# Writing B before TensorE's side work, and convolution fills three units apart, in a two-layer selective-scan kernel

**Trace summary.** How to read it: one execution, slowest core, us unless ns; L and a number is a source line. 1 busy time by engine, 2 the same in 40 slices (tenths; PEclk the granted TensorE clock), 3 DMA queues, 4 the chain that set the end, 5 groups by cost and what they waited for, 6 DMA issues and landing times.

```text
span 2627.7 us, 35043 instructions
## 1 busy us (share of the span) xinstructions
PE 2049.6 (78%) x10936; PEld 1477.7 (56%) x10936; DVE 2263.1 (86%) x2395; ACT 1353.3 (52%) x2210; POOL 1576.7 (60%) x740
## 2 busy tenths in 40 slices
PE   4777878868787887878688796877978868778786
PEld 2455646555564555555466565656656556565565
DVE  3398989898998989899989979789798897988997
ACT  1555453644545364545447455474564745646453
POOL 0256656565656556475757657576575664765676
PEclk8888887988788787988699898898988988879798
DMA  2133434343343434343365645555556554564675
GB/s 70 55 118 104 147 110 137 114 133 126 117 131 100 143 113 136 115 131 124 124 202 191 195 158 183 186 188 190 169 178 195 183 181 157 190 197 158 198 228 160
DMA packets 189127, 396.34 MB, mean 151 GB/s; under 512 B 20800, under 2 KB 105088, under 8 KB 188928
## 3 DMA queue, kind: packets, MB, share of 16 engines
q1 hardware_dynamic: 183136, 384.90, 45.6%
q0 software_dynamic: 4096, 8.40, 1.0%
q10 hardware_dynamic: 1696, 0.60, 0.1%
HBM read 370.36 MB, written 23.46 MB: 150 GB/s over the span
## 4 chain that ended last, share of the span: by engine, by line
PE 30%; issue 26%; DVE 25%; POOL 11%; ACT 4%; DMA 2%; SPq 1%; DVEq 1%; POOLq 0%; ACTq 0%
DVE hs L896 9%; DVE b_ps L888 9%; PE side_ps L463 7%; POOL weighted L903 6%; PE y_ps L860 5%; PE b_ps L842 3%; PE side_ps L373 2%; PE side_ps L499 2%; POOL sorted_x L416 2%; PE side_ps L360 1%; PE side_ps L456 1%; PE side_ps L470 1%; PE side_ps L509 1%; POOL dt L922 1%; POOL sp_t L919 1%
## 5 line engine op out<-in xcount | busy, mean ns | idle before, releaser
L903 POOL TENSOR_TENSOR weighted<-hs,c_sb 128x1024 f32<-128x1024 f32 x512 | 1208.8, 2362 | 909.4 <-DVE hs L896 896.4
L896 DVE TENSOR_TENSOR_SCAN hs<-decay,b_ps 128x1024 f32<-128x1024 f32 x512 | 1168.4, 2282 | 43.6 <-POOL weighted L903 7.8
L888 DVE TENSOR_TENSOR b_ps<-u,b_ps 128x1024 f32<-128x1024 f32 x512 | 620.5, 1212 | 211.6 <-PE b_ps L842 207.3
L876 ACT ACTIVATE decay<-dt,A 128x1024 f32<-128x1024 f32 x512 | 582.6, 1143 | 120.2 <-DVE hs L896 119.9
L860 PE MATMUL y_ps<-ident,weighted 128*128 128x128 f32 x4096 | 623.2, 303 | 7.3 <-POOL weighted L903 5.7
L860 PEld LDWEIGHTS y_ps<-ident,weighted 128*128 128x128 f32 x4096 | 559.1, 159 | 105.2 <-issue 34.7
L842 PE MATMUL b_ps<-parts,spread 96*128 96x512 bf16 x1024 | 353.7, 431 | 194.9 <-DVE hs L896 187.6
L842 PEld LDWEIGHTS b_ps<-parts,spread 96*128 96x128 bf16 x1024 | 98.4, 110 | 357.5 <-DVE hs L896 231.3
L463 PE MATMUL side_ps<-xnT,conv_mm 128*128 128x512 f32 x512 | 244.9, 624 | 1.8 <-ACT probs L562 0.4
L373 PE MATMUL side_ps<-block_xT,expert 128*128 128x128 f32 x960 | 148.0, 304 | 23.2 <-ACT block_xT L388 16.6
L463 PEld LDWEIGHTS side_ps<-xnT,conv_mm 128*128 128x128 f32 x512 | 97.8, 201 | 106.7 <-issue 102.0
(11 more groups left out here) (168 smaller groups left out, 2738.9 us busy)
## 6 DMA issues: line engine op xcount, KB each, us to landing
c_sb<-c_rows SPq DMA_DIRECT2D x512, 512.0 KB, 3.8
expert<-in_experts SPq DMA_DIRECT2D x120, 578.0 KB, 4.6
block_x<-sorted_x SPq DMA_DIRECT2D x120, 64.0 KB, 3.4
sorted_y<-block_y SPq DMA_DIRECT2D x120, 64.0 KB, 3.5
x_tok<-in_x SPq DMA_DIRECT2D x8, 512.0 KB, 5.5
x_back<-in_x SPq DMA_DIRECT2D x8, 512.0 KB, 5.9
x<-x_back SPq DMA_DIRECT2D x8, 512.0 KB, 4.1
x_tok<-x SPq DMA_DIRECT2D x8, 512.0 KB, 7.0
```

Of the source, the lines that this page charges most:

```text
L876: act.activation(decay[ka % 4][:, :], dt[p if own else 1 - p][:, c, :], ACT.Exp, scale=A[layer][:, c, n:n + 1]).then_inc(decay_ready, 1)
L888: dve.tensor_tensor(b_ps[k % 2][:, :], u[:, c, :], b_ps[k % 2][:, :], ALU.mult).then_inc(inject_ready, 1)
L896: dve.tensor_tensor_scan(hs[k % 2][:, :], decay[k % 4][:, :], b_ps[k % 2][:, :], 0.0, ALU.mult, ALU.add)\
L903: pool.tensor_tensor(weighted[k % 4][:, :], hs[k % 2][:, :], c_sb[k % 4][:, :], ALU.mult)\
```

**Starting point.**

| | before |
|---|---|
| time, median of 3 (lowest to highest) | 2627.82 us (2624.93 to 2635.23) |
| the profiled execution: time / span | 2629.54 / 2627.7 us |
| mean granted TensorE clock, share of full speed | 0.859 |
| busy: TensorE matmul / weight load | 2049.6 us (78%) / 1477.7 us (56%) |
| busy: VectorE / ScalarE / GpSimd | 2263.1 us (86%) / 1353.3 us (52%) / 1576.7 us (60%) |
| 16 DMA engines, mean over the span | 151 GB/s |

**Task.**

```python
def layer(x, l):                              # x: 8 x 1024 x 128
    xn = layernorm(x)
    xl = silu(conv4(xn @ W_in) + conv_b)      # 256 channels, 4 taps
    z = silu(xn @ W_gate)
    dt = softplus(...)                        # 256 channels; layer 1 clips it to 1e-4 .. 10
    B, C = xl @ W_B, xl @ W_C                 # 16 states each
    for t: h = exp(dt_t * A) * h + dt_t * x_t * B_t;  y_t = sum over states of h * C_t
    out = ((y + xl * D) * z) @ W_out          # layer 0; layer 1 has no D, and a layernorm ahead of W_out
    return x + out * silu(ffn_l(xn))
```

**Modification.** TensorE's queue for unit k becomes: the output projection, the scores (layer 0), the logits and ranks (layer 1), which VectorE reads itself; then B of unit k+1; then the rest of the side work, and y. The four convolution fills (x00 to x11) move from units 8 to 11 to units 7, 10, 13 and 16; z from 13 to 17; the scores from 14 to 8; the x and B/C projections, dt, softplus and u to later units (in layer 1 dt now goes ahead of the B/C projection); the scatter from 15 to 14, the store of the second layer's result from 17 to 20. The order within the two side banks' table follows. ScalarE reads the turned scores after the silu instead of before it.

```diff
 
 
         FRONT = [
-            [(6, "tr0", 0), (6, "tr1", 1), (7, "logits", 0), (8, "x00", 0), (9, "x01", 1), (10, "x10", 0), (11, "x11", 1),
-             (13, "z0", 0), (13, "z1", 1), (13, "z2", 0), (13, "z3", 1)]
-            + [(14 + 2 * j, f"score{j}", 0) for j in range(TILES)]
-            + [(15, "proj0", 0), (17, "proj1", 0), (19, "dt00", 0), (19, "dt01", 0), (21, "dt10", 0), (21, "dt11", 0)]
-            + [(15 + 2 * j, f"turn{j}", 1) for j in range(TILES)] + [(16 + 2 * j, f"values{j}", 1) for j in range(TILES)],
-            [(6, "tr0", 1), (6, "tr1", 0), (7, "logits", 0), (8, "x00", 1), (9, "x01", 1), (10, "x10", 1), (11, "x11", 1),
-             (12, "ranks", 1), (13, "z0", 1), (13, "z1", 0), (13, "z2", 1), (13, "z3", 0),
-             (15, "proj0", 1), (17, "proj1", 1), (19, "dt00", 1), (19, "dt01", 0), (21, "dt10", 1), (21, "dt11", 0)],
+            [(6, "tr0", 0), (6, "tr1", 1), (7, "logits", 1), (7, "x00", 0), (10, "x01", 1), (13, "x10", 0), (16, "x11", 1),
+             (17, "z0", 0), (17, "z1", 1), (17, "z2", 0), (17, "z3", 1), (19, "proj0", 0), (20, "proj1", 1),
+             (21, "dt00", 0), (21, "dt01", 0), (23, "dt10", 0), (23, "dt11", 0)]
+            + [(8 + 2 * j, f"score{j}", 0) for j in range(TILES)]
+            + [(9 + 2 * j, f"turn{j}", 1) for j in range(TILES)] + [(10 + 2 * j, f"values{j}", 1) for j in range(TILES)],
+            [(6, "tr0", 1), (6, "tr1", 0), (7, "logits", 0), (7, "x00", 1), (10, "x01", 1), (12, "ranks", 1), (13, "x10", 1),
+             (16, "x11", 1), (17, "z0", 1), (17, "z1", 0), (17, "z2", 1), (17, "z3", 0),
+             (18, "dt00", 1), (19, "dt01", 1), (20, "dt10", 1), (21, "dt11", 1), (22, "proj0", 1), (23, "proj1", 1)],
         ]
         BACK = [
...
-            U = [(k, 0, n, j) for k, n, j in (BLOCK if layer_at(like) == 1 else [])] \
-                + [(k, 1, n, j) for k, n, j in (BACK[b] if b is not None else [])] \
-                + [(k, 3 if n[:4] in ("turn", "valu") else 2, n, j) for k, n, j in (FRONT[f] if f is not None else [])]
+            U = [(k, 1, n, j) for k, n, j in (BLOCK if layer_at(like) == 1 else [])] \
+                + [(k, 0 if n[:3] == "out" else 2, n, j) for k, n, j in (BACK[b] if b is not None else [])] \
+                + [(k, 0 if n[:4] in ("scor", "rank") or (f == 1 and n == "logits") else 4 if n[:4] in ("turn", "valu") else 3, n, j)
+                   for k, n, j in (FRONT[f] if f is not None else [])]
 
             return [(n, j) for k, _, n, j in sorted(U, key=lambda v: (v[0], v[1]))]
...
         S_LOAD, S_STATS, S_RSTD, S_NORM, S_TURN = 0, 1, 3, 5, 6
-        S_X, S_LOGITS, S_GATE, S_Z = 8, 7, 7, 13
-        S_PROJ, S_REST, S_SP, S_U = 15, 18, 19, 25
-        S_FFN, S_RANKS, S_OUT, S_YT = 14, 12, (4, 5), 3
+        S_X, S_LOGITS, S_GATE, S_Z = (7, 10, 13, 16), 7, 7, 17
+        S_PROJ, S_DT, S_E, S_U = (19, 22), (((21, 21), (23, 23)), ((18, 19), (20, 21))), ((22, 24), (20, 22)), 27
+        S_FFN, S_RANKS, S_OUT, S_YT = 8, 12, (4, 5), 3
 
         def sp_front(sp, B, layer, s, g, q, k):
             if k == S_LOAD:
                 sp_load_x(sp, layer, s, g)
-            if k == S_PROJ + 3:
+            if k == S_PROJ[layer] + 2:
                 r = RANK if layer == 0 else 0
                 sp.wait_ge(rows_ready, 2 * g + 2)
                 sp.dma_start(c_dram[q], proj_rows[r + NS:r + 2 * NS, :]).then_inc(c_stored, 16)
...
+        def pe_back_first(pe, B, layer, p, k):
+            for n in range(2):
+                if k == S_OUT[layer] + (n if layer == 0 else 0):
+                    if n == 0:
+                        taken(pe, B, "yT2")
+                        taken(pe, B, "yT3")
...
+        def pe_front_first(pe, B, layer, s, k):
+            if layer == 1:
+                pe_logits(pe, B, layer, k)
+            if layer == 0 and k >= S_FFN:
+                j, odd = divmod(k - S_FFN, 2)
+                if not odd and j < TILES:
+                    bank, done = fill(pe, B, f"score{j}")
+                    pe.matmul(bank[:, :], xnT[:, TAPS + j * P:TAPS + (j + 1) * P], keys[:, :], start=True, stop=True).then_inc(done, 1)
+            if layer == 1 and k == S_RANKS:
...
 
             def body(g, like):
                 for k in range(UNITS):
+                    if like >= 1:
+                        pe_back_first(pe, (g, like), layer_at(like - 1), (like - 1) % 2, k)
+                    if like + 1 < 2 * SEQS:
+                        layer, s = local(g + 1, like + 1)
+                        pe_front_first(pe, (g, like), layer, s, k)
+                    pe_b(pe, g, k, like % 2)
                     if layer_at(like) == 1:
                         pe_blocks(pe, (g, like), g - SEQS, k)
                     if like >= 1:
-                        layer, s = local(g - 1, like - 1)
-                        pe_back(pe, (g, like), layer, s, g - 1, (like - 1) % 2, k)
+                        pe_back(pe, (g, like), g - 1, (like - 1) % 2, k)
                     if like + 1 < 2 * SEQS:
                         layer, s = local(g + 1, like + 1)
                         pe_front(pe, (g, like), layer, s, g + 1, (like + 1) % 2, k)
-                    pe_b(pe, g, k, like % 2)
                     if layer_at(like + 1) == 0:
                         pe_turn(pe, (g, like), k)
...
                         mm = pe.transpose(bank[:, j * P:(j + 1) * P], xn[:, 4 * n + j, :], ident[:, :])
                     mm.then_inc(done, 1)
             w = in_w if layer == 0 else side_w
-            if k == S_LOGITS:
-                taken(pe, B, "tr0")
-                taken(pe, B, "tr1")
-                bank, done = fill(pe, B, "logits")
-                v, n = ((sel_w, E0), (gate_w, E1))[layer]
-                for j in range(TILES):
-                    mm = pe.matmul(bank[:, n * j:n * j + n], xnT[:, TAPS + j * P:TAPS + (j + 1) * P], v[:, :], start=True, stop=True)
-                mm.then_inc(done, 1)
-            if S_X <= k < S_X + 4:
-                c, t = divmod(k - S_X, 2)
+            if layer == 0:
+                pe_logits(pe, B, layer, k)
+            if k in S_X:
+                c, t = divmod(S_X.index(k), 2)
                 bank, done = fill(pe, B, f"x{c}{t}")
                 for tap in range(TAPS):
...
                 bank, done = take(act, B, "logits")
                 act.activation(probs[:, :, 0:E0], bank[:, 0:TILES * E0].rearrange("p (j e) -> p j e", e=E0),
                                ACT.Exp, scale=-1.0).then_inc(done, 1)
-            if k == S_REST + 1:
+            if k == S_PROJ[layer] + 3:
                 act.wait_ge(rest_ready, g + 1)
                 act.activation(mid[:, :], rest, ACT.Copy).then_inc(mid_ready, 1)
                 act.wait_ge(mid_ready, g + 1)
                 act.activation(parts[q][2 * NS:4 * NS, :], mid[:, :], ACT.Copy).then_inc(mid_copied, 1)
             for c in range(CH):
                 n = CH * g + c + 1
-                if k == S_SP + 2 * c:
-                    if c == 1:
-                        at_least(act, back_done, B[0])
-                        if layer == 1:
-                            act.wait_ge(scattered, 16 * TILES * (s + 1))
-                    for t in range(2):
-                        cols = slice(t * HALF, (t + 1) * HALF)
-                        bank, done = take(act, B, f"dt{c}{t}")
-                        act.activation(sp_a[c][:, cols], bank[:, :], ACT.Abs, bias=dt_bs[layer][:, c:c + 1], scale=1 / GAMMA)
-                        act.activation(dt[q][:, c, cols], bank[:, :], ACT.Relu, bias=dt_b[layer][:, c:c + 1]).then_inc(done, 1)
-                if k == S_SP + 2 * c + 3:
+                for t in range(2):
+                    if k != S_DT[layer][c][t]:
+                        continue
+                    if c == 1 and t == 0 and layer == 1:
+                        act.wait_ge(scattered, 16 * TILES * (s + 1))
+                    cols = slice(t * HALF, (t + 1) * HALF)
+                    bank, done = take(act, B, f"dt{c}{t}")
+                    act.activation(sp_a[c][:, cols], bank[:, :], ACT.Abs, bias=dt_bs[layer][:, c:c + 1], scale=1 / GAMMA)
+                    act.activation(dt[q][:, c, cols], bank[:, :], ACT.Relu, bias=dt_b[layer][:, c:c + 1]).then_inc(done, 1)
+                if k == S_E[layer][c] + 2:
                     act.wait_ge(shifted, n)
                     act.activation(sp_a[c], sp_t, ACT.Exp, scale=-GAMMA).then_inc(low_ready, 1)
             for c in range(CH):
                 n = CH * g + c + 1
-                if k == S_SP + 2 * c + 1:
-                    taken(act, B, f"dt{c}0")
+                if k == S_E[layer][c]:
+                    if c == 1:
+                        at_least(act, back_done, B[0])
                     taken(act, B, f"dt{c}1")
                     act.activation(sp_e[c], sp_a[c], ACT.Exp, scale=-GAMMA).then_inc(abs_exp, 1)
...
                     if like + 1 < 2 * SEQS:
                         layer, s = local(g + 1, like + 1)
```

(81 more changed lines are left out.)

**Predicted.** VectorE was taken to pace the kernel, busy 2263.1 of 2627.7 us. Of 207 us of waits for B, 104 us would go, less 40 us given back (15 and 25): net 64 us, so 2564 us, range 2480 to 2630.

**Outcome.** The kernel now needs 6.6% more time.

The changed kernel takes 2800.9 us (2798.87 to 2804.24, 4 runs), the kernel before 2626.53 us beside it: a ratio of 1.0658, 95% interval 1.0631 to 1.0685. That is 174 us slower; the profiled executions have spans of 2797.1 and 2627.7 us.

The account below looks back on a forecast made before the run.

Parts of the forecast that it names:

- the price of later stages: Before u: later fills push ScalarE and the softplus towards their deadlines, counted as a loss of 25 us.
- the gain from B ahead of the side work: TensorE's queue: B written first lets half of VectorE's 207 us of waits for B go, 104 us.
- The spread of the convolution fills: Units 7 to 17: four fills three units apart, each sharing some 10.5 us instead of 3.5; no separate gain given.
- The way named as strongest to slower: Side banks, first layer's 8 fronts: scores ahead of B wait for fills, 48 us, about 2664 us; slower overall 0.11.
- The start: Opening stretch: nothing hides the front and scores now stand between the fills, so 15 us are given back.

**Why the prediction was wrong.**

The forecast was a gain of 64 us, to 2564 us; the change lost 174.

**What cost the time.** The new places of the stages did: with TensorE's new queue order and all stages at their old units the kernel took 2644.3 us, with the new places 2800.9. Of these 157 us, 140 come with the convolution fills, z and the scores, since with these three put back the kernel took 2660.6 us. The loss sits around and behind z, which went from unit 13 to unit 17, with dt and the projections now right behind it. In the profiled executions VectorE is idle for 191.6 us longer than before. Of that, 143 us lie in units 17 to 24 of passes 0 to 6, which carry fronts of the first layer, and 8 to 14, which carry fronts of the second.

There TensorE has more to do than VectorE. From the scan of unit 17 to that of unit 25, in passes 3 and 11, before (stretch, its length, busy time of PE, PEld, DVE, ACT, POOL, granted clock, DMA):

```profile
642.55:685.66 43.11, 34.43 (x166) 23.01 (x166) 36.67 (x26) 27.37 (x37) 24.46 (x11) 0.84 0.30 100
1900.93:1942.01 41.08, 32.83 (x168) 23.00 (x167) 37.02 (x21) 30.21 (x52) 35.82 (x19) 0.84 0.63 200
```

and after:

```profile
685.46:734.01 48.55, 38.73 (x197) 26.77 (x197) 34.11 (x23) 33.53 (x45) 23.08 (x10) 0.89 0.28 94
2021.52:2073.76 52.24, 45.33 (x224) 29.44 (x223) 34.86 (x20) 39.00 (x64) 33.23 (x18) 0.90 0.49 161
```

Over the passes of each layer, TensorE's busy time in this stretch rises from 33.8 to 37.9 us a pass in the first layer and from 31.5 to 45.9 in the second, where VectorE's own work is 34.1 and 34.5. The granted clock isn't lower than before, so it is work and not speed. TensorE's waits for ScalarE change little: 7.6 to 9.2 us a pass in the first layer, 8.9 to 6.7 in the second, and 184.0 to 176.7 over the whole run. So most of the loss is that B and y, the two results of TensorE that VectorE takes, stand behind more of TensorE's work than the units have room for; writing B one unit (3.5 us) ahead doesn't cover that.

ScalarE's silu work, which reads the z fills, adds to it in places. It keeps ScalarE for 8.7 us (two table loads of 1.28 us and seven activations), 2.5 units of VectorE's bare work, and TensorE, which works its queue in order, stops at a fill whose bank ScalarE has yet to read. In the changed kernel VectorE waited 5.67 us for y at such a place, of which TensorE stood still for 1.15 us, and 2.31 us for a B behind a dt that had waited 3.27 us; before, beside a silu of 8.9 us, it waited 1.28 us. With y put ahead of z the kernel took 2821.7 us, and with units 17 and 18 kept free of turns, scores, projections and dt besides 2740.7 us. That is 81 us of the 161 between 2821.7 us and the 2660.6 us of the kernel without the moves of the fills, z and the scores. It took from TensorE, a pass from scan 17 to scan 25, 6.3 us of work and 6.0 us of waits for ScalarE in the first layer, 12.0 and 2.0 us in the second; the work comes in later units instead. What each is worth alone no run shows; that TensorE's work is the larger part is read from these sums. Of the other 80 us, by passes, some 14 us are the later first scan, 40 us lie in the first layer's passes, where the waits of units 7 and 11 beside the convolution fills remain (2.8 and 2.2 us a pass), and 18 us in passes 9 to 14; these were not separated by a run.

The Trainium skill, page "ScalarE: Activation LUTs", section "What ACT_TABLE_LOAD costs", gives about 1283 ns for a table load, the same for every set. The trace agrees: all 16 loads ahead of the z activations took 1283 ns.

**The step that failed: the price of later stages.** The prediction counted later fills as 25 us of pressure on ScalarE and the softplus, without a row for the figure. The stages in their new places cost 157 us against the new order alone (2800.9 and 2644.3 us), and 194 us with the old order (2823.1 us, the kernel before 2628.6 beside it). It had looked at how much work TensorE has in the three units that a convolution fill gets to itself and in units 7 to 17. It had not added up what TensorE then has in units 17 to 24, nor asked which engine reads each fill there.

**A second one: the gain from B ahead of the side work.** The prediction let half of the 207 us of waits for B go, 104 us. With the new order alone they fell from 207.3 to 198.1 us, and the kernel took 2644.3 us, 0.6% more than before. The reasoning held for the first layer: seven passes went from 1044.2 to 1010.4 us, 34 us less. In the passes with expert blocks it was reversed, 38 us more (1169.2 to 1206.9). Why the blocks do worse behind B was not settled; in units 7 to 16 of pass 11 TensorE was busy for 53.0 of 62.6 us with the new order and 50.5 of 55.8 before, so it waited more, not less.

**The spread of the convolution fills.** It was to turn four overfull units into lighter ones. In the first layer there was little to save: VectorE's waits in units 8 to 11 were 0.7 us a pass before, and none in passes 0 to 6 once B went first, with the fills still there. The fill that the prediction went by, one of 5.34 us with 7.7 us between two writes of B, fell into a unit in which VectorE had work of its own, and it waited 0.33 us for that B:

```profile
1057.49 1.23 DVE L888 TENSOR_TENSOR b_ps<-u,b_ps 128x1024 f32<-128x1024 f32 x1 [0.33 <-PE b_ps L842]
```

In the second layer the spread fills did help (units 9 to 12 of passes 9 to 14: 17.1 us from scan to scan in the changed kernel, 25.5 with the new queue order alone), but units 8 and 17 took back 9.2 us (21.0 for 11.8).

**The way named as strongest to slower,** a score that waits for a convolution fill and its ScalarE copy, put at 48 us, was not what happened: in the changed kernel the scores waited 1.1 us in all for these copies. The reverse can happen: with the fills put back among the early scores, a fill waited 10.21 us for VectorE's read of a score.

**The start.** 15 us were given for the later front in the opening stretch; the first scan starts 13.2 us later (134.3 for 121.1 us). That term was right, and it is the scores' place: with the fills and z back at their old units it starts at 133.7 us, with the scores back too at 119.3.

**What to carry to other kernels.**

Where an in-order engine does side work beside the engine that sets the pace, a stage can't be placed by the free time at its own unit alone. Add up, over a few units, what the in-order engine has there after the move (here 45.9 us on TensorE beside 34.5 us on VectorE in the second layer), and look at what each fill's reader does at that time (here 8.7 us of silu on ScalarE). And when a wait is taken away and the microseconds come back one instruction later (here 78 us less at y, then 87 us more at B), the wait was only where the delay showed: look at what stands ahead of it in the queue.

**What the runs showed that was not expected.**

In places a slower clock came on top of a stall of TensorE. In the changed kernel it was idle for 3.27 us ahead of dt at 2037.23 us; dt then ran at a granted clock of 0.50, the 1.2 GHz level, and its four instructions took 3.78 us, where the next four, at 1.00 (2.4 GHz), took 1.88. Over the run the granted clock was 0.823 after and 0.859 before, and the same 10936 matmul instructions were busy for 2132.7 instead of 2049.6 us. The clock alone doesn't set the time, though: with the new queue order alone it was 0.864, and the kernel still took 2644.3 us.
